# Layer-0 attention: one mask matmul per maximum bank, and one context bank for two head groups

## The chip, the cores and the metric

The kernel runs on all 8 cores of one Trainium2 chip. No core talks to another: four cores share a batch item, each repeats the whole of layer 0 for it and computes two of its eight 128-token tiles of layer 1. The metric is the device time in microseconds of the slowest core.

## The reference, cut to what matters

Layer 0 is a stack of four attention layers (16 heads of width 8, 1024 tokens, model width 128) with a feed-forward part each; layer 1 is one attention (16 heads of 64) and a mixture of experts. The change touches the attention of layer 0:

```
q, k, v = (xn @ W.T + b) split in 16 heads of 8          # fp32
scores  = (q k^T + rel_shift((q + u) r^T)) * 8**-0.5
scores  = where(key > query, NEG, scores)
p       = softmax(scores)                                 # row maximum, exp, sum
ctx     = p v  (16 heads side by side);  a = ctx @ Wo.T + bo
```

## The kernel before

**Tiles.** A chunk `c` is 256 queries (`CW`), so there are `NC` = 4 chunks, and `NG` = 4 groups of `GH` = 4 heads. A unit `u` is one (layer, chunk, group): 64 units in all. A chunk sees the 2, 4, 6 or 8 key tiles (128 keys) up to its own diagonal.

**Steps of a unit.** `A` computes scores with queries on the partitions, to find each row's maximum: one or more items, each filling at most one PSUM bank of 512 columns (`a_items`, line 97). An item holds `n` heads of `w` keys; on the diagonal tile a further matmul with `bmask` as weights adds the mask (line 1092), once for each head. For chunks 0 and 2 some items hold 4 heads of 128 keys or 2 heads of 256; chunks 1 and 3 have only one head in each diagonal item. VectorE reduces each bank (line 1470). `MS`, `M`, `M2` split the maximum, transpose it and send it by DMA into two rows of `qst`. `B` computes scores with keys on the partitions (lines 1116 and, for the mask of two heads at once, 1122), ScalarE takes the exponential into `prob` (916). `PV` (line 1142) multiplies: the weights are 9 columns of `vst` (8 values of a head and a one, which gives the sum), the four heads of the group write to partitions 0, 32, 64 and 96 of the one bank `ctxb`, each an array tile of its own. After the unit's last key tile `E` (ScalarE, line 924) copies `ctxb` to `osb`, `T` transposes it with two fp32 matmuls (line 1151), and VectorE takes the reciprocal of the sums (1494) and multiplies into `att` (1497). The first `PV` of the next unit waits for `E`. After the fourth group come `X`, `O`, `N2`, `L2`, `F1`, `F2` of the chunk, and `N1`, `L1`, `Q`, `KV` of the next layer's chunk.

**Order.** Every engine runs its instructions in the order of `PLAN`. `in_order` (line 149) makes it greedily from a table of estimated durations and dependencies in `make_plan`, and from the hand-set constants above it (`URGENCY`, `HEAD_START`, `BY_CHUNK`, `CHUNK0`, `LAYER0`, `LAYER3`, `LINGER`, `STACK_IN`, `HOLD`). Three banks (`NBANK`) are used in turn by `A`, `M`, `T`, `X` and the dense steps; four `prob` buffers stand between `B` and `PV`. All DMAs of the attention are issued by SP in the same order.

**Start.** GpSimd writes constants (lines 792 to 807) before it takes up the first layer norm (816).

Of the kernel before, what the change touches and what calls it, by code (L numbers as in the profile page):

```python
# [19 lines left out]
ALU = mybir.AluOpType  # L20
# [3 lines left out]
P = 128  # L24
# [3 lines left out]
NT = S // P  # L28
TPC = 2
# [60 lines left out]

def split_engine(k):

    return "DVE" if k < 2 else "Pool"
# [16 lines left out]
URGENCY = {'A': 1.42, 'B': 1.76, 'PV': 2.79, 'T': 2.87, 'E': 0.46, 'M': 4.1, 'M2': 1.07, 'S': 0.56, 'EX': 2.51, 'TP': 2.43, 'CV': 2.8, 'XA': 2.13, 'XT': 2.64, 'UP': 2.24, 'DN': 0.85, 'ROUTE': 1.58, 'WT': 1.97, 'Y': 0.82}  # L110
FIRST = 0.461
FIRST_STEPS = ("N1", "L1", "Q", "KV", "S1T", "S1", "S1R", "S2", "S2R", "SW", "SR")
HEAD_START = {'T': 0.49, 'X': 0.47, 'O': 0.1, 'N2': 0.71, 'L2': 0.26, 'F1': 0.57, 'F2': 0.15, 'N1': 0.42, 'L1': 1.06, 'KV': 0.09, 'M': 0.13, 'E': 0.49, 'S': -0.36, 'EX': 0.21, 'CV': -0.06, 'XA': 0.31, 'XT': -0.3, 'UP': 0.35, 'DN': 0.04, 'ROUTE': -1.11, 'WT': -0.11, 'Y': -0.66}


BY_CHUNK = {'A': [0, 0, 0, 0], 'B': [0.01, 0, 0, 0], 'PV': [-0.21, 0, 0.02, 0.09], 'M': [0, 0, 0, 0], 'T': [0, -0.02, 0, 0], 'Q': [-0.0, 0.21, 0.39, 0], 'N1': [0, 0, 0.21, 0], 'F1': [0, 0.01, 0, 0], 'O': [0, 0.09, 0, 0]}
CHUNK0 = {'A': 0.0, 'B': 0.0, 'PV': 0.0, 'M': 0.0, 'M2': 0.0, 'MS': 0.0, 'E': 0.0, 'T': 0.0, 'X': 0.0, 'O': 1.07, 'N2': 0.0, 'L2': 0.0, 'F1': 0.0, 'F2': 0.0, 'N1': 0.0, 'L1': 0.0, 'Q': 0.0, 'KV': 0.0, 'S1': -2.21, 'S2': 0.0, 'S2R': 0.0, 'SW': 0.0, 'SR': 0.0}
LAYER0 = {'A': 0.0, 'B': 0.0, 'PV': 0.0, 'M': 0.0, 'M2': 0.0, 'MS': 0.0, 'E': 0.0, 'T': 0.0, 'X': 0.0, 'O': 0.0, 'N2': 0.0, 'L2': 0.0, 'F1': 0.0, 'F2': 0.0, 'N1': 0.0, 'L1': 0.0, 'Q': 0.0, 'KV': 0.0, 'S1': 1.2, 'S2': 0.0, 'S2R': 0.0, 'SW': 1.91, 'SR': 0.0}
LAYER3 = {'A': 0.0, 'B': 0.0, 'PV': 0.0, 'M': 0.0, 'M2': 1.11, 'MS': 3.63, 'E': 0.0, 'T': 0.0, 'X': 0.0, 'O': 0.0, 'N2': 0.0, 'L2': 0.16, 'F1': 0.0, 'F2': 0.0, 'N1': 0.0, 'L1': 0.0, 'Q': 0.0, 'KV': 0.0, 'S1': 0.0, 'S2': 0.0, 'S2R': 0.0, 'SW': 0.0, 'SR': 0.0}
LINGER = 0.01  # L120
STACK_IN = 4.0
ROW_IN = 1.92
HOLD = 0.2
# [86 lines left out]
def make_plan():  # L210
# [54 lines left out]
    for u, (l, c, g) in enumerate(UNITS):  # L265
# [18 lines left out]
        for st in range(keys_of(u)):  # L284
# [32 lines left out]
    for i in range(3):  # L317
        step(("LW", i), 4, [("PE", mm(128)), ("DVE", .2)], [("LW", i - 1) if i else ("T", 2 * NG), ("LOAD", 0)], "bank")
# [5 lines left out]
    step(("RAW",), 4, [("DGE", .6)], [("T", 3 * NC * NG)])  # L324
# [87 lines left out]
def build(nc, x_d, wall_d, vc_d, vb_d, wt_d, fb_d, ld_d, da_d, lu_d, ua_d, rot_d, pos_d,  # L412
# [3 lines left out]
    with ExitStack() as ctx:  # L416
# [11 lines left out]
        vst = sb("vst", [P, 2, NT, H0, HD0 + 1])  # L428
# [35 lines left out]
        rz = sb("rz", [P, ABUF, TPC, GH])  # L464
# [23 lines left out]
        q1 = f32_flat(vst[:, :], "u t h d")[:, 0:NP1 * CW].rearrange("p (n t) -> p n t", n=NP1)  # L488
# [302 lines left out]
        def _(pool):  # L791
# [4 lines left out]
            if fresh(pool, "pool_zero", 3):  # L796
# [7 lines left out]
            pool.memset(vst[:, :, :, :, HD0:HD0 + 1].rearrange("p u t h o -> p (u t h) o"), 1.0)\  # L804
                .then_inc(s("ones_set"), 1)
# [57 lines left out]
        def _(act):  # L863
# [12 lines left out]
            for step in PLAN:  # L876
# [41 lines left out]
                if kind == "E":  # L918
                    u = step[1]
                    if fresh(act, "context_done", STEP_PV[("PV", u, keys_of(u) - 1)] + 1):  # L920
                        act.wait_ge(s("context_done"), STEP_PV[("PV", u, keys_of(u) - 1)] + 1)
                    if u >= 2:
                        filled(act, ("T", u - 2))
                    act.activation(osb[:, u % 2, :], ctxb[:, 0:CW], ACT.Copy).then_inc(s("context_out"), 1)  # L924
# [90 lines left out]
        def _(pe):  # L1015
# [16 lines left out]
            for step in PLAN:  # L1032
# [32 lines left out]
                if kind == "A":  # L1065
# [12 lines left out]
                    for y in range(n):  # L1078
                        head = g * GH + first + y
                        out = b[:, y * w:(y + 1) * w]  # L1080
                        queries = qst[0:KDOT, c, head, x * P:(x + 1) * P]
                        if whole:
                            mm = pe.matmul(out[:, 0:whole].rearrange("p (j t) -> p j t", t=CW), queries,  # L1083
                                           kst[0:KDOT, l % 2, k0 // CW:(k0 + whole) // CW, head, :],
                                           start=True, stop=w > whole or not diagonal)
                        if w > whole:
                            mm = pe.matmul(out[:, whole:w], queries,  # L1087
                                           kst[0:KDOT, l % 2, (k0 + whole) // CW, head, 0:w - whole],
                                           start=True, stop=not diagonal)
                        if diagonal:  # L1090

                            mm = pe.matmul(out[:, w - P:w], bmask[:, :], identb[:, :], start=False, stop=True)  # L1092
                    mm.then_inc(s("bank_full"), 1)
                if kind == "M":
                    u = step[1]
                    if u == 0:
                        if fresh(pe, "ones_set", 3):
                            pe.wait_ge(s("ones_set"), 3)
# [26 lines left out]
                if kind == "PV":  # L1125
# [3 lines left out]
                    if st == 0:  # L1129
                        if u == 0:  # L1130
                            if fresh(pe, "context_zero", 1):
                                pe.wait_ge(s("context_zero"), 1)
                            if fresh(pe, "ones_set", 3):
                                pe.wait_ge(s("ones_set"), 3)
                        else:
                            if fresh(pe, "context_out", u):
                                pe.wait_ge(s("context_out"), u)
# [3 lines left out]
                    for r in range(GH):  # L1141
                        mm = pe.matmul(ctxb[32 * r:32 * r + HD0 + 1, CW - w:CW], vst[:, l % 2, st, g * GH + r, :],  # L1142
                                       prob[:, n % PBUF, r, 0:w], start=(st == 0), stop=(st == keys_of(u) - 1))
                    mm.then_inc(s("context_done"), 1)
                if kind == "T":
                    u = step[1]
                    if fresh(pe, "context_out", u + 1):
# [610 lines left out]
```

## Time and profile before

| | us |
|---|---|
| median of 3 runs | 862.99 |
| lowest, highest | 862.67, 928.87 |
| the profiled execution | 864.5 |
| its span (slowest core, core 1) | 862.7 |
| spans of the eight cores | 856.1 to 862.7 |

The profile is that of core 1. Its rows give busy times by engine and by group of instructions; a matmul's duration contains its latency, so back-to-back matmuls overlap in the records, and what one costs is better read from the chain of work that ended last or from the distance between starts. The layer-0 attention fills the stretch from 72 to 708 us; before it stand loading and the first chunks, after it layer 1.

### The profile page before, as it was taken

What the parts mean: (1) busy time and instruction counts of PE and PEld (TensorE: products, weight loads), DVE (VectorE), ACT (ScalarE), POOL (GpSimd) and SP (SyncE); (2) the same over time, 40 slices, a digit from 0 to 9 for tenths busy, and PEclk for the clock granted to TensorE, in tenths of its full rate; (3) what the DMA queues carried; (4) which work ended last, traced back from release to release, by engine and by line L of the source; (5) the groups of instructions that cost most, each with busy time, mean ns of one, the idle gap of its engine ahead of it and who ended that gap; (6) DMA issues with size and microseconds to landing.
All of it is one profiled execution on the core that took longest, in us unless ns stands there. A gap on an engine that the chain in (4) does not pass through costs nothing.

```text
span 862.7 us, 18303 instructions; the slowest of 8 cores (856.1 to 862.7 us)
## 1 busy us (share of the span) xinstructions
PE 784.6 (91%) x7450; PEld 517.2 (60%) x7450; DVE 586.1 (68%) x1433; ACT 501.7 (58%) x730; POOL 149.1 (17%) x296
## 2 busy tenths in 40 slices
PE   3659999999998999999997999999999999888898
PEld 2426556567665565666665556666665667556577
DVE  4758777876687777777786777678788434367543
ACT  2105556666656757566665656667656774566652
POOL 4222122212113321121223212112201001000000
PEclk9968999999999999999999999999999999999999
DMA  4763322302011402020122210220300201000021
GB/s 117 178 151 101 91 73 65 84 2 79 8 50 39 129 9 76 11 76 2 50 84 55 83 31 18 69 100 2 83 2 2 82 1 43 15 1 1 1 56 38
DMA packets 34515, 46.57 MB, mean 54 GB/s; under 512 B 5850, under 2 KB 30320, under 8 KB 31472
## 3 DMA queue, kind: packets, MB, share of 16 engines
q1 hardware_dynamic: 34432, 45.41, 19.2%
q8 instruction: 59, 0.97, 0.5%
q14 instruction: 24, 0.20, 0.1%
HBM read 35.56 MB, written 9.57 MB: 52 GB/s over the span
## 4 chain that ended last, share of the span: by engine, by line
PE 70%; DVE 17%; ACT 6%; DMA 2%; issue 2%; POOL 1%; SPq 1%; DVEq 0%; POOLq 0%; ACTq 0%
PE ctxb L1142 13%; PE scores L1116 12%; PE bank L1083 10%; DVE mxb L1470 5%; PE bank L1183 4%; PE scores L1173 3%; DVE mxa L1470 3%; PE scores L1122 3%; PE bank L1092 3%; PE bank L1324 2%; ACT prob L916 2%; DVE xn L1395 2%; PE scores L1299 2%; PE bank L1151 2%; PE bank L1053 2%
## 5 line engine op out<-in xcount | busy, mean ns | idle before, releaser
L916 ACT ACTIVATE prob<-scores 128x1024 f32<-128x1024 f32 x320 | 289.6, 937 | 168.6 <-PE scores L1116 95.4
L1470 DVE TENSOR_REDUCE mxa<-bank 128x1 f32<-128x512 f32 (+3 forms) x352 | 208.6, 634 | 54.0 <-PE bank L1092 53.0
L1083 PE MATMUL bank<-kst,qst 96*128 96x512 bf16 (+1 forms) x640 | 193.4, 346 | 17.5 <-DMA kst<-scr 7.6
L1116 PE MATMUL scores<-qst,kst 98*128 98x256 bf16 (+1 forms) x1280 | 188.1, 263 | 0.7 <-ACT prob L916 0.6
L1470 DVE TENSOR_REDUCE mxb<-bank 128x1 f32<-128x512 f32 x256 | 164.5, 682 | 33.2 <-PE bank L1083 32.8
L1142 PE MATMUL ctxb<-prob,vst 128*9 128x256 f32 (+1 forms) x2560 | 152.4, 359 | 0.0
L1116 PEld LDWEIGHTS scores<-qst,kst 98*128 98x128 bf16 x1280 | 118.4, 98 | 36.0 <-issue 4.6
L1083 PEld LDWEIGHTS bank<-kst,qst 96*128 96x128 bf16 x640 | 60.9, 99 | 78.0 <-issue 23.8
L1092 PE MATMUL bank<-identb,bmask 128*128 128x128 bf16 x512 | 101.4, 226 | 0.0
L1142 PEld LDWEIGHTS ctxb<-prob,vst 128*9 128x9 f32 x2560 | 55.0, 90 | 69.7 <-issue 29.9
L1122 PE MATMUL scores<-bmask,identb 128*128 128x256 bf16 x256 | 67.7, 278 | 0.0
L816 POOL TENSOR_SCALAR vare<-mv 128x2 f32<-128x2 f32 x40 | 10.1, 252 | 271.5 <-DVE mv L1389 271.4
L1092 PEld LDWEIGHTS bank<-identb,bmask 128*128 128x128 bf16 x512 | 51.9, 101 | 5.7 <-issue 0.3
L1087 PE MATMUL bank<-kst,qst 96*128 96x128 bf16 x256 | 48.1, 226 | 7.0 <-DMA kst<-scr 6.4
L842 POOL TENSOR_SCALAR mxs<-mxa 128x8 bf16<-128x8 f32 x64 | 15.9, 248 | 164.3 <-DVE mxa L1477 106.5
L924 ACT ACTIVATE osb<-ctxb 128x256 f32<-128x256 f32 x64 | 24.6, 384 | 32.9 <-PE ctxb L1142 32.8
L1400 DVE TENSOR_TENSOR h<-bank,h 128x256 f32<-128x256 f32 x32 | 13.6, 424 | 35.0 <-PE bank L1183 26.6
L1183 PE MATMUL bank<-wall,hid 128*128 128x128 f32 x256 | 33.6, 287 | 1.4 <-DVE mxa L1470 0.8
L1022 PE MATMUL bank<-ident,xn 128*128 128x128 f32 x72 | 15.9, 304 | 20.9 <-DVE xn L1395 19.0
L1183 PEld LDWEIGHTS bank<-wall,hid 128*128 128x128 f32 x256 | 31.4, 200 | 4.2 <-issue 2.3
L1173 PE MATMUL scores<-x2t,wall 128*128 128x256 f32 x128 | 31.7, 390 | 1.9 <-ACT x2t L869 1.6
L1087 PEld LDWEIGHTS bank<-kst,qst 96*128 96x128 bf16 x256 | 25.7, 101 | 12.1 <-DMA kst<-scr 6.7
(194 smaller groups left out, 1068.3 us busy)
## 6 DMA issues: line engine op xcount, KB each, us to landing
scr<-parts SPq DMA_DIRECT2D x48, 128.0 KB, 1.9
qst<-scr SPq DMA_DIRECT2D x16, 384.0 KB
qst<-scr SPq DMA_DIRECT2D x16, 256.0 KB
wall<-in_moe SPq DMA_DIRECT2D x14, 224.0 KB, 2.6
scr<-parts SPq DMA_DIRECT2D x48, 64.0 KB, 1.8
kst<-scr SPq DMA_DIRECT2D x16, 192.0 KB
wall<-in_wall SPq DMA_DIRECT2D x4, 576.0 KB, 5.2
qst<-scr SPq DMA_DIRECT2D x16, 128.0 KB
```

The lines of the kernel that those rows point to most:

```text
L916: act.activation(prob[:, e % PBUF, :, 0:w], scores[n % 2][:, :, 0:w], ACT.Exp, scale=SCALE0).then_inc(s("scores_free"), 1)
L924: act.activation(osb[:, u % 2, :], ctxb[:, 0:CW], ACT.Copy).then_inc(s("context_out"), 1)
L1053: mm = pe.matmul(b[:, x * CW:(x + 1) * CW], wall[:, l % 2, w:w + D], xt[:, k % 2, :], start=True, stop=True)
L1083: mm = pe.matmul(out[:, 0:whole].rearrange("p (j t) -> p j t", t=CW), queries, kst[0:KDOT, l % 2, k0 // CW:(k0 + whole) // CW, head, :], s ...
L1087: mm = pe.matmul(out[:, whole:w], queries, kst[0:KDOT, l % 2, (k0 + whole) // CW, head, 0:w - whole], start=True, stop=not diagonal)
L1092: mm = pe.matmul(out[:, w - P:w], bmask[:, :], identb[:, :], start=False, stop=True)
L1116: mm = pe.matmul(scores[n % 2][:, r, 0:w], kst[0:KMAX, l % 2, st // TPC, g * GH + r, st % TPC * P:(st % TPC + 1) * P], qst[0:KMAX, c, g * ...
L1122: mm = pe.matmul(scores[n % 2][:, r - 1:r + 1, 0:P], identb[:, :], bmask[:, :].unsqueeze(1).to_broadcast([P, 2, P]), start=False, stop=True)
L1142: mm = pe.matmul(ctxb[32 * r:32 * r + HD0 + 1, CW - w:CW], vst[:, l % 2, st, g * GH + r, :], prob[:, n % PBUF, r, 0:w], start=(st == 0), s ...
L1173: mm = pe.matmul(scores[n % 2][:, m, :], wall[:, k // NC % 2, W1 + m * P:W1 + (m + 1) * P], x2t[:, k % 2, :], start=True, stop=True)
L1183: mm = pe.matmul(b[:, x * P:(x + 1) * P], hid[:, m, x * P:(x + 1) * P], wall[:, k // NC % 2, W2 + m * P:W2 + (m + 1) * P], start=(m == 0), ...
L1470: ins = dve.tensor_reduce(out, bank_of(step)[:, 0:n * w].rearrange("p (h t) -> p h t", h=n), AX_X, ALU.max)
```

## The change

1. In an `A` item on the diagonal the mask is added by one matmul over all `n` heads of the bank (a strided output and a broadcast `identb`), after the heads' own matmuls. Only the first head's matmul carries `start`.
2. Heads are paired across two groups: `vst` holds for each pair the values and the one of the first head, nine zeros, and those of the second. `PV` now loads 18 columns: (values, zeros) for the even group, (zeros, values) for the odd one. Both groups of a pair accumulate in the same bank.
3. So `E` and `T` run once for each two units, and with them the wait of the first `PV`; the reciprocal takes 16 sums in one instruction, and two multiplies write `att`, one for each 128 queries.
4. GpSimd writes the zeros at the start. The columns of `Wv` and `bv` and the rows of `Wo` are permuted on the host.
5. The constants of the order and the dependencies in `make_plan` follow.

```diff
-URGENCY = {'A': 1.42, 'B': 1.76, 'PV': 2.79, 'T': 2.87, 'E': 0.46, 'M': 4.1, ...}
+URGENCY = {'A': 1.42, 'B': 1.89, 'PV': 2.79, 'T': 2.87, 'E': 0.46, 'M': 3.83, ...}
-LINGER = 0.01
-STACK_IN = 4.0
+LINGER = 0.03
+STACK_IN = 5.0
-HOLD = 0.2
+HOLD = 0.16
...
-            deps += [("E", u - 1)] if st == 0 and u else []
+            deps += [("E", u - 1)] if st == 0 and u and not g % 2 else []
...
-        step(("E", u), 0, [("ACT", .38)], [pvs[-1]] + ([("T", u - 2)] if u >= 2 else []))
-        step(("T", u), 1, [("PE", .22), ("DVE", .3)], [("E", u)], "bank")
+        if g % 2:
+            step(("E", u), 0, [("ACT", .38)], [pvs[-1]] + ([("T", u - 4)] if u >= 4 else []))
+            step(("T", u), 1, [("PE", .22), ("DVE", .5)], [("E", u)], "bank")
...
-        vst = sb("vst", [P, 2, NT, H0, HD0 + 1])
+        vst = sb("vst", [P, 2, NT, PAIRS, 3, SLOT])
...
-            pool.memset(vst[:, :, :, :, HD0:HD0 + 1].rearrange("p u t h o -> p (u t h) o"), 1.0)\
-                .then_inc(s("ones_set"), 1)
+            pairs = vst[:, :].rearrange("p u t h z d -> p (u t h) z d")
+            pool.memset(pairs[:, :, 0:3:2, HD0:HD0 + 1], 1.0).then_inc(s("ones_set"), 1)
+            pool.memset(pairs[:, :, 1, :], 0.0).then_inc(s("ones_set"), 1)
...
-                        if diagonal:
-
-                            mm = pe.matmul(out[:, w - P:w], bmask[:, :], identb[:, :], start=False, stop=True)
+                    if diagonal:
+
+                        mm = pe.matmul(b[:, 0:n * w].rearrange("p (y t) -> p y t", y=n)[:, :, w - P:], bmask[:, :],
+                                       identb[:, :].unsqueeze(1).to_broadcast([P, n, P]), start=False, stop=True)
...
-                        mm = pe.matmul(ctxb[32 * r:32 * r + HD0 + 1, CW - w:CW], vst[:, l % 2, st, g * GH + r, :],
-                                       prob[:, n % PBUF, r, 0:w], start=(st == 0), stop=(st == keys_of(u) - 1))
+                        both = vst[:, l % 2, st, g // 2 * GH + r, g % 2:g % 2 + 2, :].rearrange("p z d -> p (z d)")
+                        mm = pe.matmul(ctxb[32 * r:32 * r + 2 * SLOT, CW - w:CW], both,
+                                       prob[:, n % PBUF, r, 0:w], start=(st == 0 and not g % 2),
+                                       stop=(st == keys_of(u) - 1 and g % 2 == 1))
...
-                    dve.reciprocal(rz[:, u % ABUF], v[:, :, :, HD0]).then_inc(s("rz_ready"), 1)
...
-                    dve.tensor_tensor(
-                        att[:, k % 2, :, g * GH * HD0:(g + 1) * GH * HD0].rearrange("p t (h d) -> p t h d", h=GH),
-                        v[:, :, :, 0:HD0], rz[:, u % ABUF].unsqueeze(3).to_broadcast([P, TPC, GH, HD0]),
-                        ALU.mult).then_inc(free(step), 1)
...
+                    dve.reciprocal(z, v[:, :, :, :, HD0]).then_inc(s("rz_ready"), 1)
...
+                    for x in range(TPC):
+                        ins = dve.tensor_tensor(out[:, x], v[:, x, :, :, 0:HD0],
+                                                z[:, x].unsqueeze(3).to_broadcast([P, GH, 2, HD0]), ALU.mult)
+                    ins.then_inc(free(step), 1)
```

## Rows read from the trace of the kernel before

**Rows 1.** The page, parts 1 and 2: busy us, and tenths in 40 slices.
```profile
PE 784.6 (91%) x7450; PEld 517.2 (60%) x7450; DVE 586.1 (68%) x1433; ACT 501.7 (58%) x730; POOL 149.1 (17%) x296
...
PE   3659999999998999999997999999999999888898
```

**Rows 2.** Busy time by stretch: us, then each engine (instructions), granted clock, DMA.
```profile
0.00:72.00 72.00, 40.08 (x203) 27.15 (x204) 42.49 (x117) 12.76 (x19) 20.86 (x48) 0.86 0.59 145
72.00:708.00 636.00, 605.92 (x6220) 389.83 (x6217) 466.43 (x1097) 408.72 (x543) 125.63 (x243) 1.00 0.18 52
```

**Rows 3.** Chain that ended last, its shares by line in 72 to 708 us.
```profile
by line: PE ctxb L1142 18.0%; PE scores L1116 15.2%; PE bank L1083 12.9%; DVE mxb L1470 7.2%; PE bank L1183 4.5%; PE scores L1173 4.3%; DVE mxa L1470 3.8%; PE scores L1122 3.3%; PE bank L1092 3.2%; ACT prob L916 3.0%; PE bank L1151 2.6%; DV
```

**Rows 4.** Waits in 72 to 708 us: who waited for whom, us, times, longest.
```profile
PEld ctxb L1142 <- issue: 29.9, 123, 0.8
...
PEld bank L1151 <- ACT osb L924: 13.0, 33, 1.0
PEld bank L1083 <- DVE mxb L1470: 12.2, 30, 0.8
...
PEld bank L1083 <- DVE mxa L1470: 8.3, 24, 0.6
...
PE bank L1151 <- ACT osb L924: 4.1, 12, 0.8
```

**Rows 5.** Page, part 5: the mask matmuls of the maximum banks, whole span.
```profile
L1092 PE MATMUL bank<-identb,bmask 128*128 128x128 bf16 x512 | 101.4, 226 | 0.0
```

**Rows 6.** The chain in order of time, 355 to 367 us: start, us, what.
```profile
355.80 0.23 PE bank L1151 x2
...
363.35 0.11 PE scores L1122
363.46 0.06 PE bank L1087
363.51 0.06 PE bank L1092
363.57 0.06 PE bank L1087
363.63 0.06 PE bank L1092
...
363.92 1.68 PE ctxb L1142 x32
365.60 0.02 issue
365.62 0.39 ACT osb L924
366.01 0.04 issue
366.06 0.44 PE bank L1151 x2
```

**Rows 7.** Groups by line and shape, VectorE in 72 to 708 us: xcount | busy, mean ns | idle.
```profile
L1497 DVE TENSOR_TENSOR att<-bank,rz 128x64 f32<-128x64 f32 x63 | 14.1, 224 | 2.2
...
L1494 DVE RECIPROCAL rz<-bank 128x8 f32<-128x8 f32 x63 | 12.6, 199 | 10.2 <-PE bank L1151 9.9
```

**Rows 8.** Weight loads of 9 and of 64 columns: ns min/median/max, first and last start.
```profile
L1142 PEld LDWEIGHTS ctxb<-prob,vst x2560: 86/91/93, 72.2 to 707.7; 128*9 128x9 f32 x197
...
L1324 PEld LDWEIGHTS bank<-kst,qst x384: 132/137/179, 762.1 to 844.6; 128*64 128x64 f32 x192
```

**Rows 9.** Timeline of TensorE around a run of PV: start, us, engine, line.
```profile
310.79 0.38 PE L1083 MATMUL bank<-kst,qst 96*128 96x512 bf16 x1
311.09 1.70 PE L1142 MATMUL ctxb<-prob,vst 128*9 128x256 f32 x32
312.77 0.44 PE L1022 MATMUL bank<-ident,xn 128*128 128x128 f32 x2
```

**Rows 10.** Timeline of GpSimd at the start.
```profile
2.23 0.55 POOL L804 MEMSET vst<- 128x256 f32 x1
2.62 0.32 POOL L806 MEMSET wtp<- 128x202 bf16 x1
2.89 0.84 POOL L807 MEMSET mxs<- 128x896 bf16 x1
3.93 0.23 POOL L816 TENSOR_SCALAR vare<-mv 128x2 f32<-128x2 f32 x1 [0.20 <-DVE mv L1389]
```

More of the change, by code:

```diff
@@ L88, in keys_of @@
     return (UNITS[u][1] + 1) * TPC
+SLOT = HD0 + 1
+PAIRS = H0 // 2
 def split_engine(k):
@@ L317, in make_plan @@
     for i in range(3):
-        step(("LW", i), 4, [("PE", mm(128)), ("DVE", .2)], [("LW", i - 1) if i else ("T", 2 * NG), ("LOAD", 0)], "bank")
+        step(("LW", i), 4, [("PE", mm(128)), ("DVE", .2)], [("LW", i - 1) if i else ("T", 2 * NG + 1), ("LOAD", 0)], "bank")
     for c in range(NC):
@@ L323, in make_plan @@
     end = ("PV", len(UNITS) - 1, NT - 1)
-    step(("RAW",), 4, [("DGE", .6)], [("T", 3 * NC * NG)])
+    step(("RAW",), 4, [("DGE", .6)], [("T", 3 * NC * NG + 1)])
     step(("L2W",), 4, [("DGE", 3.0)], [end])
@@ L921, in _ @@
                         act.wait_ge(s("context_done"), STEP_PV[("PV", u, keys_of(u) - 1)] + 1)
-                    if u >= 2:
-                        filled(act, ("T", u - 2))
-                    act.activation(osb[:, u % 2, :], ctxb[:, 0:CW], ACT.Copy).then_inc(s("context_out"), 1)
+                    if u >= 4:
+                        filled(act, ("T", u - 4))
+                    act.activation(osb[:, u // 2 % 2, :], ctxb[:, 0:CW], ACT.Copy).then_inc(s("context_out"), 1)
                 if kind == "X":
@@ L1081, in _ @@
                         queries = qst[0:KDOT, c, head, x * P:(x + 1) * P]
+                        first_here = y == 0 or not diagonal
                         if whole:
@@ L1084, in _ @@
                                            kst[0:KDOT, l % 2, k0 // CW:(k0 + whole) // CW, head, :],
-                                           start=True, stop=w > whole or not diagonal)
+                                           start=first_here, stop=w > whole or not diagonal)
                         if w > whole:
@@ L1088, in _ @@
                                            kst[0:KDOT, l % 2, (k0 + whole) // CW, head, 0:w - whole],
-                                           start=True, stop=not diagonal)
-                        if diagonal:
-                            mm = pe.matmul(out[:, w - P:w], bmask[:, :], identb[:, :], start=False, stop=True)
+                                           start=first_here, stop=not diagonal)
+                    if diagonal:
+                        mm = pe.matmul(b[:, 0:n * w].rearrange("p (y t) -> p y t", y=n)[:, :, w - P:], bmask[:, :],
+                                       identb[:, :].unsqueeze(1).to_broadcast([P, n, P]), start=False, stop=True)
                     mm.then_inc(s("bank_full"), 1)
@@ L1682 @@
     swapped = swap[by_place]
+    paired = np.arange(D).reshape(NG // 2, 2, GH, HD0).transpose(0, 2, 1, 3).reshape(-1)
     wq, wk = turned("Wq"), turned("Wk")
```

61 lines of the change are left out of this document (35 added, 26 removed).

## The prediction

> **What bounds the kernel now.** I read the page first: TensorE is busy 91% of the span, VectorE 68%, ScalarE 58%, and the slices show TensorE at nine tenths almost everywhere from the fifth slice on [rows 1]. Then the busy time by stretch, because the change touches only the attention of layer 0: of the 636 us from 72 to 708, TensorE is busy 605.9 and VectorE 466.4 [rows 2]. That says "TensorE", but a matmul's record contains its latency, so it doesn't say which of its instructions cost time. For this I read the chain that ended last. Its shares in that stretch go to TensorE's large groups, with 11.0% of VectorE's reductions (7.2 + 3.8) between them, and 3.0% of exponentials [rows 3]. So TensorE sets the pace, and now and then it waits for a bank that VectorE has still to reduce: its weight loads stood idle 12.2 and 8.3 us for that [rows 4]. A TensorE microsecond taken out here should mostly be a microsecond of the result; one taken off VectorE brings a fraction; one off ScalarE nothing, save where TensorE stands waiting for it.
>
> **The mask matmuls.** Per group and layer, chunks 0 and 2 each have one item of four heads and two items of two; the others have one head in each. So 3 + 2 = 5 mask matmuls fall away in each of 2 chunks, for 16 layer-groups: 160 of the 512 [rows 5]. Their record of 226 ns invites a sum of 36 us, and that is the trap: in the chain one stands for 0.06 us, as does the equally wide score matmul beside it [rows 6]. That is about what 128 columns take at 2.4 GHz (53 ns), and the merged matmul streams the same columns. What falls away is the rest, some 5 ns each: 160 x 0.005 = **0.8 us**. Bounds: 0, if the strided output costs as much, and 1.6 at 10 ns each.
>
> The Trainium skill (TensorE: Matmul & The Clock Gate, Back-to-back issue gap) gives pairs of weight load and matmul of 128 columns about 81 ns each in a stream. By an estimate from that page a removed one would bring 81 - 53 = 28 ns, 4.5 us for 160. The chain's pairs at 0.06 us do not bear that out [rows 6].
>
> **E and T once for two units.** 32 of the 64 `T` go. The chain holds 2.6% of 636 us = 16.5 us of them, for 63 steps [rows 3, 7], 0.26 us each: 32 x 0.26 = **8.4 us**. Bounds: 7.4 (0.23 us, the step at 355.80) and 14.1 (0.44, the step at 366.06) [rows 6]. Beside the streaming stands the wait for the copy of `ctxb`: in [rows 6] PV ends, the copy takes 0.39 us, and only then the transposes begin. Over the stretch the weight loads waited 13.0 us for it and TensorE itself 4.1 [rows 4]. Half of 4.1 is the lower bound (2.1), half of 17.1 the upper (8.5), as a wait of the load is partly covered by the matmul still running. I take **4.3 us**, a little nearer the lower. ScalarE loses 32 copies of 0.39 us, 12.5 us, which lie in its spare time otherwise.
>
> **VectorE's part.** A pair costs 2 x (199 + 224) = 846 ns now and about 199 + 2 x 224 = 647 ns then (the reciprocal has 16 elements instead of 8, a few ns) [rows 7]: 32 x 0.2 = 6.4 us off VectorE. Bounds 0 and 6.4; VectorE holds a good tenth of the chain and is 73% busy, so I take a quarter, **1.5 us**. In return the last evacuation before `X` takes 0.65 us instead of 0.42. Sixteen hand-overs times 0.23 would be 3.7 us if none had cover; other chunks' work covers most: **+1.0**.
>
> **The wide weights.** PV's streaming is the same: 256 columns of `prob`, whatever the number of weight columns. Loads of 9 columns take 91 ns and of 64 take 137 [rows 8]: 0.84 ns a column, so 18 columns take about 7.5 ns more. A run of four key tiles takes 1.68 us from first start to the next group's start [rows 9]; 3.5 full steps at 0.43 (an estimate: 4 x 256 columns at 2.4 GHz) are 1.5, and the rest is the opening and closing of the run, so within it the loads lie under the previous matmuls. The work that hides them is 0.2 us of streaming per set of four loads (0.1 in the half-wide last step) against 4 x 15 ns. Exposed are the openings, 123 seen by the waits [rows 4]: 123 x 0.0075 = **+0.9 us**, 3.7 if all four loads of each show. With no cover at all: 2560 x 7.5 ns = 19.2 us.
>
> **Fewer openings.** The first PV of an odd unit no longer waits for a copy, so runs can join across a pair. Each run costs about 0.2 us around it: in [rows 9] 512 columns, 0.21 us by 4 x 0.053, begin 0.30 before PV, so 0.09 before, and as much after. Between 0 and 32 joins, 0 to 6.4 us: **1.5**, since four `prob` buffers limit a run to four tiles anyway.
>
> **The start.** GpSimd gets 1152 more elements to write before its first layer norm step. 896 took 0.84 us, and the strided 256 took 0.39 from start to start [rows 10]: 1.1 to 1.8 us. Its idle time before line 816 was 0.20, so 0.9 to 1.6 us of the first layer norm, which heads everything, is late: **+1.2**. Queued behind it are the layer norms of the other chunks, and so SP's first writes and reads of the stacked operands. In the permuted weights nothing has another size.
>
> **The order.** Constants change too, and with them SP's queue: loads, `SW`, `SR` and the maximum rows go in another order. No row prices this. TensorE's idle time bounds it: 636 - 605.9 = 30.1 us in the stretch and 72 - 40.1 = 31.9 before it [rows 2]. I put it at 0 with both signs in the range.
>
> **Sum.** -0.8 - 8.4 - 4.3 - 1.5 + 1.0 + 0.9 - 1.5 + 1.2 = -13.4 us. Against the profiled span 862.7 that is 849.3; the execution's 864.5 is 1.8 above its span, and the median of the runs 0.3 above it. Against the median: **849.6 us**, 1.6% less.
>
> **Rivals.**
>
> *A, VectorE takes the place.* TensorE runs ahead and waits for banks instead. For it: 11% of the chain already lies in reductions [rows 3]. Against it: VectorE idles 170 us of the stretch [rows 2]. It decides if the waits for banks, 20.5 us on the loads, grow by more than half of what TensorE saves. Then only VectorE's 6.4 us stay: 863 - 6.4 = **856.6**.
>
> *B, the order pays.* Runs of PV join wherever they can (6.4 instead of 1.5) and a tenth of the 62 us of idle time goes with it: 849.6 - 4.9 - 3 = **841.7**. For it: a copy and its transposes are the narrowest link of a short unit. Against it: the other waits don't hang on `ctxb`.
>
> *C, the wide loads lie open (the slower side).* If a tile of the array can't take its next 9 + 9 columns while it works, each of the 2560 loads shows 7.5 ns: 849.6 - 0.9 + 19.2 = **867.9**. It decides at 5.5 ns a load (14.3 / 2560). Against it: the tight run of [rows 9].
>
> *D, the order costs.* An early load or a hand-over of layers ends up behind something else. A quarter of the idle time of both stretches again is 15.5 us: **865**.
>
> *E, the strided mask write is slow.* The 96 merged matmuls (32 of 512 columns, 64 of 256) stream 32,768 columns, 13.7 us at 2.4 GHz. At half speed the time is 849.6 + 13.7 = **863**, no change. The row against it: line 1122 writes two separated runs of 128 already, in 0.11 us [rows 6], which is full speed for 256 columns. The Trainium skill (PSUM — Partial Sum Buffer, Specifications) says that any non-contiguous access slows matmuls significantly; by that rule this rival would be the forecast, and the trace disagrees for runs of 128.
>
> **How the numbers follow.** Forecast, 844 to 855: 0.42. A 0.17, B 0.20, C 0.05, D 0.12, E 0.04. The likeliest is the forecast: 849.6. Leaving out a tenth on either side, the range goes from a little beyond B, 839, to between A and C, 862. Two per cent is about what can be told from no change here; it lies at 845.7 and 880.3. Faster by more: nearly all of B and a fifth of the forecast, 0.28. Slower by more: only the far tails of C and D, 0.03. Within: 0.69.
>
> **What would show it.** Line 1151 with 64 instead of 128 records, and about 1.3% of the stretch in the chain; the waits of TensorE for `osb` halved. Line 1092's busy time falling by tens of us while the time falls by one: right for the mask step. Loads of 18 columns at about 98 ns, and a run of four key tiles still 1.7 us: right for cover; 1.9 would be C. The first `vare` at about 5.1 instead of 3.93. The attention's end at about 695 instead of 708. Waits for reductions well above 20.5 us would be A. The prediction is wrong if the stretch keeps its length although these counts fall, or if it shrinks by more than 20 us, which these parts can't give.

## The result, and the profile after

| | before | after |
|---|---|---|
| median of the runs | 863.27 us | 853.04 us |
| range of the comparable runs | 862.67 to 863.55 | 852.24 to 854.24 |
| span of the profiled execution (slowest core) | 862.7 us | 850.5 us |
| TensorE busy, instructions | 784.6 us, 7450 | 777.2 us, 7226 |
| PV's runs in issue order (stretches of consecutive `PV` steps on TensorE) | 147 | 165 |

The ratio is 0.9881, interval 0.9862 to 0.99: 10.2 us, 1.2% less. The forecast was 849.6, so the gain fell short of the 13.4 us of its sum by 3.2. The last row was counted in the order of TensorE's steps that each kernel writes. In some executions the cores of one die run at a lower granted clock and the whole takes some per cent longer (928.87 us once, for the kernel before): ratios and intervals leave those out, medians here and below do not.

The page of the changed kernel, busy time and tenths in 40 slices, which answer to [rows 1]:

```profile
PE 777.2 (91%) x7226; PEld 501.3 (59%) x7226; DVE 577.9 (68%) x1401; ACT 487.7 (57%) x696; POOL 150.4 (18%) x297
...
PE   3679989999989999999999999999999999889898
...
L1102 PE MATMUL bank<-identb,bmask 128*128 128x128 bf16 (+2 forms) x352 | 88.3, 251 | 0.0
```

512 mask matmuls became 352 and the 160 that left took only 13 us of record with them (101.4 in [rows 5]), since those that stayed are longer. The attention's stretch of [rows 2], here on core 7, which is the slowest of this execution:

```profile
72.00:708.00 636.00, 606.15 (x5990) 381.61 (x5988) 456.28 (x1068) 400.88 (x518) 126.69 (x242) 1.00 0.18 51
```

TensorE is as busy as before over the 636 us (606.2 and 605.9), with 230 instructions fewer, because what follows layer 0 now begins inside that stretch. Its idle time is 29.9 us where it was 30.1. The chain's shares by line for 72 to 708 us, against [rows 3]:

```profile
by line: PE ctxb L1156 19.0%; PE scores L1127 16.3%; PE bank L1093 13.9%; DVE mxb L1487 4.8%; PE scores L1188 4.2%; PE bank L1198 4.0%; DVE mxa L1487 3.9%; PE scores L1133 3.4%; PE bank L1102 3.2%; PE bank L1062 2.1%; ACT prob L925 2.0%; PE
```

VectorE's reductions hold 8.7% instead of 11.0%, PV, scores and maximum matmuls more. So TensorE decides more often, not less: in the changed kernel rival A did not come. `T` has dropped off the printed part of the line. The waits of the same stretch, against [rows 4]:

```profile
PEld ctxb L1156 <- ACT prob L925: 19.7, 59, 0.8
...
PEld bank L1173 <- DVE att L1519: 10.1, 16, 1.5
PEld bank L1093 <- DVE mxa L1487: 9.8, 27, 0.5
...
PEld bank L1093 <- DVE mxb L1487: 9.0, 23, 0.8
...
PE bank L1173 <- DVE att L1519: 4.7, 6, 1.3
...
PEld bank L1166 <- ACT osb L933: 4.1, 10, 0.6
```

The wait of `T` for the copy fell from 13.0 us (33 times) to 4.1 (10 times), and TensorE's own from 4.1 to 0.5 us. Waits for banks stand at 18.8 us (20.5 before). Two others have grown: PV's loads wait 19.7 us for exponentials (4.5 on core 7 before), and `X` waits 10.1 + 4.7 us for `att` (7.1 + 1.5 on core 7 before). The instructions on the tiles `osb` and `ctxb`:

```profile
L1166 PE MATMUL bank<-ident,osb x64: 270/273/332, 71.7 to 698.5; 128*128 128x128 f32 x64
```

```profile
L1156 PEld LDWEIGHTS ctxb<-prob,vst x2560: 93/98/124, 63.5 to 697.2; 128*18 128x18 f32 x197
```

The timelines around a run of PV and at GpSimd's start, which answer to [rows 9, 10]:

```profile
366.30 1.71 PE L1156 MATMUL ctxb<-prob,vst 128*18 128x256 f32 x32
367.94 0.61 PE L1127 MATMUL scores<-qst,kst 98*128 98x256 bf16 x4
```

```profile
2.61 1.17 POOL L814 MEMSET vst<- 128x1152 f32 x1
...
4.75 0.23 POOL L825 TENSOR_SCALAR vare<-mv 128x2 f32<-128x2 f32 x1
```

Loads of 18 columns take 98 ns against 91 in [rows 8], and a run of four key tiles takes 1.64 us to the next group's start against 1.68: the wider loads lie under the streaming. The zeros push the first `vare` from 3.93 to 4.75 us (the median of the cores from 4.00 to 4.75).

### The profile page after: what moved, and what is told of

It is laid out like the page before. It is cut to its first block, busy times and chain, and to the rows that moved or that the text cites. A ratio compares the mean times of both kernels' runs of the same rounds, so it can differ in the third digit from the quotient of the medians.

```text
span 850.5 us, 17717 instructions; the slowest of 8 cores (846.5 to 850.5 us)
## 1 busy us (share of the span) xinstructions
PE 777.2 (91%) x7226; PEld 501.3 (59%) x7226; DVE 577.9 (68%) x1401; ACT 487.7 (57%) x696; POOL 150.4 (18%) x297
## 3 DMA queue, kind: packets, MB, share of 16 engines
q1 hardware_dynamic: 34432, 45.41, 19.7%
## 4 chain that ended last, share of the span: by engine, by line
PE 73%; DVE 14%; ACT 5%; issue 3%; POOL 2%; SPq 1%; DMA 1%; DVEq 0%; POOLq 0%; ACTq 0%
PE ctxb L1156 14%; PE scores L1127 13%; PE bank L1093 11%; DVE mxb L1487 4%; PE bank L1198 3%; PE scores L1188 3%; DVE mxa L1487 3%; PE scores L1133 3%; PE bank L1339 3%; PE bank L1102 3%; PE bank L1062 2%; PE scores L1314 2%; ACT prob L925 2%; PE bank L1245 2%; PE bank L1234 1%
## 5 line engine op out<-in xcount | busy, mean ns | idle before, releaser
L1487 DVE TENSOR_REDUCE mxa<-bank 128x1 f32<-128x512 f32 (+3 forms) x352 | 207.9, 633 | 53.6 <-PE bank L1102 52.6
L1093 PE MATMUL bank<-kst,qst 96*128 96x512 bf16 (+1 forms) x640 | 189.9, 346 | 9.1 <-DVE nm L1504 2.2
L1487 DVE TENSOR_REDUCE mxb<-bank 128x1 f32<-128x512 f32 x256 | 163.7, 681 | 38.1 <-PE bank L1093 37.3
L1156 PE MATMUL ctxb<-prob,vst 128*18 128x256 f32 (+1 forms) x2560 | 158.0, 361 | 1.7 <-ACT prob L925 1.6
L1093 PEld LDWEIGHTS bank<-kst,qst 96*128 96x128 bf16 x640 | 59.0, 99 | 77.8 <-issue 26.8
L1156 PEld LDWEIGHTS ctxb<-prob,vst 128*18 128x18 f32 x2560 | 57.1, 97 | 74.5 <-issue 27.7
L1102 PE MATMUL bank<-identb,bmask 128*128 128x128 bf16 (+2 forms) x352 | 88.3, 251 | 0.0
L825 POOL TENSOR_SCALAR vare<-mv 128x2 f32<-128x2 f32 x40 | 10.1, 252 | 260.5 <-DVE mv L1404 260.4
L1097 PE MATMUL bank<-kst,qst 96*128 96x128 bf16 x256 | 41.7, 224 | 0.6 <-DVE mxb L1487 0.4
L1102 PEld LDWEIGHTS bank<-identb,bmask 128*128 128x128 bf16 x352 | 35.3, 100 | 4.4
L1198 PEld LDWEIGHTS bank<-wall,hid 128*128 128x128 f32 x256 | 29.9, 192 | 5.0 <-ACT prob L925 2.1
L836 POOL TENSOR_TENSOR h<-h,vb 128x256 f32<-128x256 f32 x32 | 23.2, 725 | 50.7 <-DVE xn L1410 33.0
L1031 PEld LDWEIGHTS bank<-ident,xn 128*128 128x128 f32 x72 | 7.9, 146 | 39.3 <-DVE xn L1410 28.0
```

The lines of the kernel that those rows point to most:

```text
L1031: mm = pe.transpose(b[:, x * P:(x + 1) * P], src[:, t, :], ident[:, :])
L1097: mm = pe.matmul(out[:, whole:w], queries, kst[0:KDOT, l % 2, (k0 + whole) // CW, head, 0:w - whole], start=first_here, stop=not diagonal)
L1102: mm = pe.matmul(b[:, 0:n * w].rearrange("p (y t) -> p y t", y=n)[:, :, w - P:], bmask[:, :], identb[:, :].unsqueeze(1).to_broadcast([P, n ...
L1156: mm = pe.matmul(ctxb[32 * r:32 * r + 2 * SLOT, CW - w:CW], both, prob[:, n % PBUF, r, 0:w], start=(st == 0 and not g % 2), stop=(st == ke ...
L1198: mm = pe.matmul(b[:, x * P:(x + 1) * P], hid[:, m, x * P:(x + 1) * P], wall[:, k // NC % 2, W2 + m * P:W2 + (m + 1) * P], start=(m == 0), ...
L1487: ins = dve.tensor_reduce(out, bank_of(step)[:, 0:n * w].rearrange("p (h t) -> p h t", h=n), AX_X, ALU.max)
```

## Experiments

Times are medians. The ratio is to the kernel before, run between them on the same chip.

**One part at a time on the kernel before, in its own order.**

*mask_only*: the kernel before with the merged mask matmul alone.

```diff
-                            mm = pe.matmul(out[:, w - P:w], bmask[:, :], identb[:, :], start=False, stop=True)
+                        mm = pe.matmul(b[:, 0:n * w].rearrange("p (y t) -> p y t", y=n)[:, :, w - P:], bmask[:, :],
+                                       identb[:, :].unsqueeze(1).to_broadcast([P, n, P]), start=False, stop=True)
```

> The kernel before with one edit: one mask matmul for all heads of a maximum bank. Same constants, same order. 160 matmuls and weight loads fewer, the same columns. Theory 1 (only the columns cost): 862.2 to 863.3, at most 1 us less than before. Theory 2 (each removed matmul costs the 28 ns of the estimate from the TensorE page, or its share of the chain, 60 ns): 4.5 to 9.6 us less, 853 to 858.5. Theory 3 (the strided write is slow): 865 or more.

864.09 us, ratio 1.0009 [0.9994, 1.0023]. Taking 160 instructions off the engine that is 91% busy brings nothing that can be seen: by the interval it is 0.5 us less at most, so zero lies inside and the term of 0.8 us just outside.

*wide_only*: the kernel before with 18 columns of values as PV's weights (a head and its neighbour, with a zeroed pad behind the last). The second nine rows of each result are computed and read by nobody.

```diff
-        vst = sb("vst", [P, 2, NT, H0, HD0 + 1])
+        vst = sb("vst", [P, 2, NT, H0 + 1, HD0 + 1])
...
-                        mm = pe.matmul(ctxb[32 * r:32 * r + HD0 + 1, CW - w:CW], vst[:, l % 2, st, g * GH + r, :],
+                        both = vst[:, l % 2, st, g * GH + r:g * GH + r + 2, :].rearrange("p z d -> p (z d)")
+                        mm = pe.matmul(ctxb[32 * r:32 * r + 2 * HD0 + 2, CW - w:CW], both,
```

> The kernel before, but PV loads 18 columns of weights (its head's nine and the next head's nine, whose results nobody reads); the order is that of before. Theory 1 (the load lies under the previous matmul, only the opening of a run shows it): 0.9 to 3.7 us more than before, and four matmuls still start 0.22 us after the four before them. Theory 2 (the array can't take the next columns while it works): up to 19 us more, 0.23 us.

863.39 us against 863.57, ratio 1.0001 [0.9987, 1.0014]. The loads are as long as in the changed kernel by their median and cost nothing that can be seen:

```profile
L1144 PEld LDWEIGHTS ctxb<-prob,vst x2560: 93/98/100, 70.2 to 704.9; 128*18 128x18 f32 x197
```

Rival C (19 us) is excluded, and so are the 3.7 us of four open loads at each opening. The interval goes from 1.1 us less to 1.2 more, so the term of 0.9 is neither shown nor excluded.

*paired_before_order*: all of the change's steps, but in the list of the kernel before, with the `E` and `T` of even units struck out of it (`make_plan` and the constants are those of before).

```diff
-PLAN = make_plan()
+PLAN = [s for s in make_plan() if s[0] not in ("E", "T") or s[1] % 2]
```

> The changed kernel's steps (one mask matmul, pairs, zeros) in the order of the kernel before, step by step, with E and T of the even units taken out and nothing moved: 147 runs of PV. This is what the sum of the prediction was made for, which put the order at 0. Theory 1 (the terms of the sum hold, and the changed kernel lost 3 us by its 18 more runs of PV): 849 to 851. Theory 2 (every order fits one set of steps, and the pairing without a new order disturbs it as the old constants did): 865 or more. Theory 3 (the terms are half as large, as double_t says of the transposes, and the new order won the rest): 855 to 860.

858.99 us against 862.35, ratio 0.9957 [0.9943, 0.9971]: 3.7 us by the ratio. This is the change without its re-planning, and it is a quarter of what was forecast for it. The waits on core 7 from 60 to 720 us point to the reason; first the kernel before, then this one:

```profile
PEld bank L1022 <- DVE xn L1395: 13.7, 20, 1.5
PEld bank L1151 <- ACT osb L924: 13.2, 34, 1.0
PEld bank L1083 <- DVE mxb L1470: 12.2, 30, 0.8
...
PEld bank L1158 <- DVE att L1497: 7.1, 15, 0.7
```

```profile
PEld bank L1030 <- DVE xn L1409: 15.7, 23, 1.5
PEld bank L1092 <- DVE mxb L1486: 13.8, 34, 0.8
...
PEld bank L1172 <- DVE att L1518: 9.7, 16, 0.9
...
PEld bank L1165 <- ACT osb L932: 8.1, 23, 0.9
```

The wait for the copy fell by 5.1 us, and those for the layer norm, the reductions and `att` rose by 2.0 + 1.6 + 2.6 = 6.2 in its place (all of the weight loads). TensorE arrives earlier at things that other engines have not finished. The chain's shares from 72 to 708 us say the same:

```profile
by line: PE ctxb L1155 17.9%; PE scores L1126 14.6%; PE bank L1092 12.6%; DVE mxb L1486 8.0%; PE bank L1197 4.4%; DVE mxa L1486 4.3%; PE scores L1187 4.2%; PE scores L1132 3.2%; PE bank L1101 3.0%; ACT prob L924 2.8%; DVE xn L1409 2.5%; iss
```

The reductions hold 12.3% of it, where they held 11.0: in the order of before, some of rival A's mechanism did come. The 32 `T` that left were 7.4 us of streaming alone, at the 0.23 us of the shorter one in [rows 6]; 3.7 us of the whole change reached the end.

**One part undone in the changed kernel.**

*sep_masks*: separate mask matmuls again, all else as after.

```diff
-                        mm = pe.matmul(b[:, 0:n * w].rearrange("p (y t) -> p y t", y=n)[:, :, w - P:], bmask[:, :],
-                                       identb[:, :].unsqueeze(1).to_broadcast([P, n, P]), start=False, stop=True)
+                            mm = pe.matmul(out[:, w - P:w], bmask[:, :], identb[:, :], start=False, stop=True)
```

> The changed kernel with a mask matmul for each head again, the order unchanged. Theory 1 (only columns cost): 853 to 854. Theory 2 (a removed matmul is worth 28 to 60 ns): 857.5 to 863.

854.23 us, 0.9886 [0.9871, 0.9902]: 1.2 us above the changed kernel by the medians, 0.4 by the ratios, with intervals that overlap. With mask_only from the other side: something from 0 to 2 us that no run tells from 0. Rival E (13.7 us) is excluded. The chain of the changed kernel shows the same, a merged mask of 512 columns and then one of 256:

```profile
353.64 0.22 PE bank L1102
...
354.08 0.11 PE bank L1102
```

0.22 us for four runs of 128 and 0.11 for two, the 0.06 apiece of [rows 6]. The Trainium skill (PSUM — Partial Sum Buffer, Specifications) says that any non-contiguous access slows matmuls significantly; these writes, in separated runs of 128 columns, did not show it.

*double_t*: every `T` of the changed kernel transposes twice, the first time into an unused part of its bank: 64 transposes more, without a copy or a wait more.

```diff
+                    for x in range(TPC):
+                        pe.transpose(b[:, CW + x * P:CW + (x + 1) * P], osb[:, u // 2 % 2, x * P:(x + 1) * P], ident[:, :])
```

> The changed kernel; T transposes osb twice, the first time into the half of its bank that nobody reads: 64 more transposes in 32 steps, no more copies, waits or bank uses. Theory 1 (streaming only: 0.22 to 0.27 us a step): 7.0 to 8.6 us more, 860 to 862. Theory 2 (what a T costs is mainly the wait for the copy and the bank): 2 to 5 us more.

856.31 us, 0.9914 [0.99, 0.9928]: 3.3 us, 0.10 us a step (2.8 us by the ratios, whose intervals just touch). What a step costs TensorE itself stands in its timeline:

```profile
360.36 0.41 PE L1166 MATMUL bank<-ident,osb 128*128 128x128 f32 x2
360.61 0.38 PE L1168 MATMUL bank<-ident,osb 128*128 128x128 f32 x2
360.83 0.38 PE L1127 MATMUL scores<-qst,kst 98*128 98x256 bf16 x2
```

The added pair takes 0.22 us from start to start, 7.0 us in 32 steps, of which 3.3 reached the end. The busy time of 72 to 708 us on core 7:

```profile
72.00:708.00 636.00, 609.53 (x6048) 387.14 (x6049) 456.69 (x1069) 399.65 (x517) 126.70 (x242) 1.00 0.18 51
```

TensorE's idle time went from 29.9 to 26.5 us: the other half of the added work fitted into waits. So about half of what was added counts; for work taken away, paired_before_order's 3.7 us is of the same size, but it holds all parts of the change.

*split_runs*: a 32-column bf16 matmul over the whole array, into an unused part of the context's bank, ahead of each of the 155 `PV` that follow another `PV`. It closes and opens the run of PV once more each time.

```diff
+                    here = PE_ORDER.index(step)
+                    if PE_ORDER[here - 1][0] == "PV" and (st or u % 2):
+                        pe.matmul(ctxb[:, CW:CW + 32], identb[:, :], identb[:, 0:32], start=False, stop=False)
```

> The changed kernel with a matmul of 32 columns of the whole array, into columns of the context bank that nobody reads, ahead of each PV that follows another (155 places): PV's runs become 320 instead of 165. Theory 1 (to leave and to open a run costs some 0.2 us): 155 x 0.2 = 31 us and 155 x 0.02 of streaming, so 880 to 890. Theory 2 (the gaps seen around a run are the latency of what stands beside it, and no cost): 856 to 862.

883.56 us, 1.023 [1.0216, 1.0245]: 30.5 us, 0.197 us for each of 155. The timeline shows what it costs in its place:

```profile
316.27 0.63 PE L1161 MATMUL ctxb<-prob,vst 128*18 128x256 f32 x8
316.83 0.19 PE L1158 MATMUL ctxb<-identb 128*128 128x32 bf16 x1
316.95 0.63 PE L1161 MATMUL ctxb<-prob,vst 128*18 128x256 f32 x8
```

From one `PV` to the next it is 0.68 us here, of which its streaming is 0.43 (the prediction's estimate for a full step): 0.25 above it, in all 155 places alike on core 7. The same 155 pairs of `PV` in the changed kernel start 0.02 us above their streaming. So the split takes 0.235 us of TensorE's time, 36 us in all, and 30.5 of them, 0.197 each, reach the end: five sixths, where of the doubled transposes it was half. What a TensorE microsecond is worth depends on where in the order it stands. The prediction's 0.2 us around a run was about right. The price contains the small matmul itself: 0.013 us of streaming (32 columns at 2.4 GHz, an estimate) and whatever of its weight load of 128 columns lies open; no run adds the same matmul without a change of tiling. The Trainium skill (TensorEngine Tiling (Array Packing), Key Properties) says that a change of tiling mode drains TensorE; 0.235 us is what leaving and coming back took here, with that matmul.

*late_zeros*: the zeros are written right behind `MS` of unit 0 (at 53.5 us on core 7), after the first layer norms.

```diff
-            pool.memset(pairs[:, :, 1, :], 0.0).then_inc(s("ones_set"), 1)
...
+                if step == ("MS", 0):
+                    pool.memset(pairs[:, :, 1, :], 0.0).then_inc(s("ones_set"), 1)
```

> The changed kernel; GpSimd writes the zeros only ahead of its first maximum step, where it waits anyway, instead of before the first layer norm. Theory 1 (the zeros hold up the first layer norm by 0.9 to 1.6 us, and that reaches the end): 851.4 to 852.2. Theory 2 (the loads of the start cover it): no change, 853.

853.96 us, 0.9882 [0.9862, 0.9902]: no gain that can be seen. The first `vare` came at 3.91 us again instead of 4.75 (median of the cores), but the attention's last copy ended no earlier (698.0 us against 697.2). An effect as small as the term's 1.2 us stays inside the noise of the two intervals.

**The order.** The constants and the dependencies together make a new list of all steps; even an unchanged constant meets other steps.

*before_new_order*: the kernel before with the constants of the changed one (158 runs of PV).

```diff
-LINGER = 0.01
-STACK_IN = 4.0
+LINGER = 0.03
+STACK_IN = 5.0
...
```

> The kernel before with the new constants of the order and nothing else: 158 runs of PV instead of 147. Theory 1 (the new constants do nothing by themselves or cost their 11 runs): 863 to 867. Theory 2 (the new order is the better one, whatever the kernel): 855 to 861.

866.85 us, 1.0044 [1.0027, 1.0061]: 3.3 us slower by its median. The constants aren't better as such.

*old_order*: the changed kernel with the constants of before (146 runs of PV), the same lines the other way round.

> The changed kernel with both edits, but with the constants of the order of before. 146 runs of PV instead of 165. Theory 1 (each run costs 0.2 us, and 19 more of them is what the prediction missed): 849 to 851, below the changed kernel's 853. Theory 2 (the new constants win back elsewhere more than the runs cost): 853 to 860.

897.22 us, 1.0385 [1.0364, 1.0405]. *pair_old_order*, the same with separate masks also:

> The changed kernel with a mask matmul for each head and with the constants of the order of before: the pairing of two groups alone. By the plan PV runs in 146 runs (before: 147). Theory 1 (the pairing brings the whole gain, and the new order adds nothing): 850 to 853. Theory 2 (the new order is needed for the gain, since the old constants were set for other steps): 856 to 862.

898.83 us, 1.0414 [1.0394, 1.0435]. Both lie far above every theory that was put down for them. So the change with constants that weren't set for it is 33 us slower than the kernel before (by the ratio), and with others 10 faster. Two things make it so. The first is the new plan itself: on core 7 the attention's last copy of `ctxb` ends at 722.0 us, against 698.1. TensorE runs short of work there, and then its clock falls to its lower level, 1.2 GHz:

```profile
153.00:157.00 4.00, 2.12 (x11) 0.73 (x10) 3.39 (x8) 0.00 (x0) 0.54 (x4) 1.00 0.86 220
157.00:164.00 7.00, 6.34 (x29) 3.49 (x28) 5.12 (x11) 1.79 (x2) 0.56 (x3) 0.51 0.13 25
540.00:543.00 3.00, 1.22 (x7) 0.63 (x7) 1.49 (x7) 0.00 (x0) 1.26 (x6) 0.97 0.38 107
543.00:550.00 7.00, 5.04 (x30) 3.53 (x34) 2.26 (x6) 2.61 (x3) 0.00 (x0) 0.52 0.41 114
```

2.12 of 4 us busy, then 7 us at a granted clock of 0.51; later 1.22 of 3, then 7 us at 0.52. Over its whole attention, 72 to 722 us, this core's granted clock is 0.98 and TensorE idle for 38.2 us; in the changed kernel, 72 to 698, it is 1.00 and 29.6. By an estimate from that, up to 0.02 x 650 = 13 us of the 24 are the clock, and 9 the idle time. The chain in between names a row of reductions (`mxa` L1487 x4, 2.43 us) with nothing beside them. The second is in layer 1, below. What can be said is that the order alone decides over more than all of the steps together.

*unpaired_new_order*: the reverse of paired_before_order. The changed kernel's list, into which each even unit's `E` and `T` are put back (the copy behind its last `PV`, the transposes at least two TensorE steps later); merged masks, 9 columns.

```diff
-PLAN = make_plan()
+def with_even_units(plan):
...
+    for step in plan:
+        out.append(step)
+        waiting = [(u, n - (step[0] in PE_STEPS)) for u, n in waiting]
+        while waiting and waiting[0][1] <= 0 and not open_maximum(out):
+            out.append(("T", waiting.pop(0)[0]))
+        if step in last:
+            out.append(("E", last[step]))
+            waiting.append((last[step], 2))
...
+PLAN = with_even_units(make_plan())
```

> The changed kernel without the pairing: 9 columns of weights, a copy and a T for each unit, reciprocal and multiply as before, no zeros at the start; the order is that of the changed kernel step by step (165 runs of PV), with E of the even units right behind their last PV and T two to nine steps of TensorE later, as before. So the difference to the changed kernel is the pairing in one fixed order. Theory 1 (the terms of the prediction: transposes 8.4, wait for the copy 4.3, VectorE 1.5, less 1.2 for the zeros, 0.9 and 1.0): 11 us above the changed kernel, 862 to 867. Theory 2 (double_t showed 3.3 us for the transposes' streaming, so the pairing in a fixed order is worth little and the old order was simply worse for it): 856 to 860.

883.38 us, 1.0232 [1.0212, 1.0251]: 30 us above the changed kernel, where the terms of the prediction had made it 11. Its waits, core 7, 60 to 720 us, and below them those of the changed kernel:

```profile
PEld ctxb L1168 <- ACT osb L948: 13.7, 15, 2.3
PEld bank L1177 <- ACT osb L948: 11.6, 20, 2.2
PE ctxb L1168 <- ACT osb L948: 9.4, 12, 2.0
...
PE bank L1177 <- ACT osb L948: 4.4, 7, 2.0
```

```profile
PEld bank L1166 <- ACT osb L933: 4.5, 11, 0.6
```

39 us of waits for the copy (4.5 + 0.5 + 0.3 in the changed kernel), 23 of them by `PV` itself: the first `PV` of the odd unit stands behind the evacuation of the even one, up to 2.3 us long. The changed kernel has no wait of `PV` for it of 2 us or more in all, nor has the kernel before, whose list puts other work there. So in this list the dependency that the shared context bank takes away is worth more than the work it saves. (The insertion is mine and a planner would place these steps better, so 30 us is the price in this list, not the worth of pairing. That the unpaired kernel could not be given an order as good is not shown: its own order with the new constants takes 866.85 us, but they were not set for it.)

*linger*: the changed kernel with a stronger pull to stay with the kind of step in hand (123 runs of PV instead of 165).

```diff
-LINGER = 0.03
+LINGER = 0.15
```

> The changed kernel with LINGER 0.15 instead of 0.03 and nothing else: the order stays longer with one tiling, 123 runs of PV instead of 165. Theory 1 (each run costs 0.2 us and nothing else moves): 42 x 0.2 = 8.4 us less, 844.6. Theory 2 (longer runs make the maxima and exponentials wait, and the order is tuned as a whole): 853 or more.

882.41 us, 1.0225 [1.0207, 1.0242], 29 us slower although 42 openings less should bring 42 x 0.197 = 8.3. Core 7, 60 to 720 us, first linger, then the changed kernel:

```profile
PEld ctxb L1156 <- ACT prob L925: 19.4, 50, 0.8
...
PEld bank L1093 <- DVE mxa L1487: 17.6, 49, 0.8
PEld bank L1093 <- DVE mxb L1487: 16.3, 38, 0.8
...
PEld scores L1127 <- ACT prob L925: 8.7, 20, 0.8
```

```profile
PEld ctxb L1156 <- ACT prob L925: 19.7, 59, 0.8
...
PEld bank L1093 <- DVE mxa L1487: 11.5, 32, 0.5
...
PEld bank L1093 <- DVE mxb L1487: 9.0, 23, 0.8
...
PEld scores L1127 <- ACT prob L925: 2.2, 7, 0.6
```

The loads of the maximum matmuls wait 33.9 us for their banks instead of 20.5. This fits maximum items that come bunched, faster than VectorE reduces them. But ScalarE is late as well: the loads of the score matmuls wait 8.7 us for exponentials instead of 2.2, and from 72 to 708 us these hold 5.3% of the chain instead of 2.0%, the reductions 11.1% instead of 8.7. Few openings and evenly spread work for the other engines pull against each other; the changed kernel's plan pays for 18 openings more than before and is still faster. The 29 us were not divided between the two.

**Where the new constants gain.** In the profiled executions, by the median of the eight cores, the last copy of `ctxb` ends at 703.1 us in the kernel before, 699.3 in paired_before_order, 711.6 in before_new_order and 697.2 in the changed kernel. What follows it takes 154.1, 155.7, 151.4 and 151.4 us. So the new constants, which set layer 1's order too, bring about 3 us behind the attention, and bring them to the unpaired kernel as well.

No version beat the changed kernel.

## Why the prediction was right or wrong

**Size and sign, right; composition, half wrong.** The time lies 3.4 us above 849.6. But the steps were forecast to bring 13.4 us and the order nothing; measured, the steps in the order of before bring 3.7 us (0.43%), and the order brings the rest, from ratio 0.9957 to 0.9881, 6.6 us (each ratio is sure to 0.15 or 0.2%). That the sum came near is partly luck.

- **"A TensorE microsecond taken out here should mostly be a microsecond of the result"**: this premise failed. It was read from the chain's shares ([rows 3]; over the whole span TensorE holds 70% of the chain). Added streaming came through at 3.3 of 7.0 us (double_t), though added changes of tiling at 30.5 of 36 (split_runs); removing 7.4 us of streaming and 5.1 us of waits brought 3.7, everything else of the change included (paired_before_order). The chain names TensorE wherever it is late; that another engine is about to be late on many of these pieces is what the waits suggest that grew when `T` left.
- **E and T once for two units**: the term of 8.4 + 4.3 us was oversized. The counts behind it came as said (64 records instead of 128; the load's wait down 5.1 us in the same order, 8.9 in the new one). All parts together made 3.7 us in the old order, and the wait turned into waits for `xn`, `mxb` and `att`.
- **VectorE's part**: the reciprocal of 16 elements takes 247 ns, not "about 199", and a product 218:

```profile
L1519 DVE TENSOR_TENSOR att<-bank,rz 128x64 f32<-128x64 f32 x64 | 11.3, 218 | 1.1
L1513 DVE RECIPROCAL rz<-bank 128x16 f32<-128x16 f32 x32 | 7.9, 247 | 8.2 <-PE bank L1166 8.0
```

  A pair costs 247 + 2 x 218 = 683 ns instead of 846, so 5.2 us came off VectorE in 32 pairs where 6.4 were expected. The **hand-over** of +1.0 was too low as a wait: `X` waited 10.1 + 4.7 = 14.8 us for `att`, against 7.1 + 1.5 = 8.6 in the kernel before (core 7). How much of either reached the end was not taken apart.
- **Mask matmuls, 0.8**: small, as said, but no run tells it from 0 (0.5 at most by mask_only, 0.4 by sep_masks' ratio), and the warning against the record's 36 us was the useful part.
- **Wide loads, 0.9**: 98 ns was right, cover was right, and the openings don't show (0.1 by the ratio, give or take 1.2).
- **Fewer openings, -1.5**: wrong in sign. The price of 0.2 us held (0.197 at the end), the count did not: 18 runs more, +3.5 us at that price. The step assumed the old order with joins. In the order of before not one came (147 runs in paired_before_order too), and the plan made anew changes over more often.
- **The start, +1.2**: the first `vare` came 0.8 us late, but late_zeros shows nothing of it at the end; 1.2 us would be hard to see there.
- **"The order ... I put it at 0"**: the second failure. It is worth -6.6 us here, +3.3 on the unpaired kernel and some +38 (897.22 - 858.99) with the paired steps and the constants of before. Against the same steps in the order of before, the attention ends 2.1 us earlier (699.3 to 697.2) and what follows it is 4.3 us shorter (155.7 to 151.4). So most of what the order is worth lies outside the stretch that the prediction counted, and some 3 us of it come to the unpaired kernel too. Which steps make it, and whether some of that work was only moved ahead of the attention's end, was not isolated.
- **Rivals.** B said that the order pays, and it does, but by other means: no joins. C and E are excluded. A did not come in the changed kernel (waits for banks 18.8 us instead of 20.5); in the order of before it came in part, with the reductions' share of the chain up and 858.99 us near its 856.6. D is what the same steps do with the constants unchanged, far beyond its 15.5 us bound: the idle time of the kernel before bounds what an order can gain, not what a new one can lose.
- **The attention's end**: 695 was forecast from 708; on that core (core 1) the last copy of `ctxb` ended at 698.2 instead of 708.5 us. But this core had been the latest: by the cores' medians it is 697.2 instead of 703.1, 5.9 us where 13 were forecast.

## What to carry to other kernels

Where three engines are 57 to 91% busy, work taken off the busiest one may count for much less than its time: doubling a small step in place is a cheap way to estimate that factor before summing removed work. The factor belongs to the step and its place (half for the transposes here, five sixths for the openings). When steps leave a planned schedule, price the step in the frozen order and the new plan by itself; an order tuned for the one set of steps can be worth more, with either sign, than the steps (here 3.7 against 6.6, and 38 the wrong way). Ask of a shared buffer not only what work it saves but which dependency it takes away, and see that the order uses it. And see where in the kernel a new order gains: here more of it lay behind the changed part than in it.

## What the runs showed of the hardware

- **Changing between the four-tile PV and whole-array matmuls takes 0.235 us for the pair of changes, a 32-column matmul between them included** (155 in split_runs; 0.197 each at the end), whereas 256 mask matmuls instead of 96 for the same columns, inside a stream of the same kind, cost 0 to 2 us in all (sep_masks, mask_only).
- **The clock falls in the middle of layer 0.** In old_order TensorE ran at its lower level for about 7 us after each of the sparse stretches shown (busy 2.12 of 4 us, and 1.22 of 3), so an order that starves it pays twice. On core 7 the changed kernel has only one stretch at the lower level between 72 and 698 us, behind a wait for weights (7.43 us of `vb<-in_vb` in the chain, from 100.51 on):

```profile
105.00:115.00 10.00, 7.68 (x61) 4.81 (x61) 5.18 (x15) 3.63 (x6) 1.85 (x4) 0.83 0.61 188
```

- **A granted clock of 0.81 through layer 1.** In old_order's profiled execution six of eight cores had it from about 751 us to the end, and in pair_old_order's all eight from about 754. Core 6, and core 2, which was spared:

```profile
780.00:800.00 20.00, 19.86 (x162) 13.42 (x160) 11.74 (x40) 11.40 (x27) 0.00 (x0) 0.81 0.00 1
```

```profile
780.00:800.00 20.00, 18.38 (x168) 12.23 (x170) 13.80 (x52) 13.16 (x32) 0.00 (x0) 1.00 0.01 2
```

  Their spans are 893.8 and 874.6 us with the attention's end at 723.2 and 720.5, so of the 43 us between this execution's span and the changed kernel's (850.5) some 17 are this clock (19.2 - 2.7) and the rest is the order with what it did to the clock before. 0.81 is neither of the two levels. The Trainium skill (TensorE: Matmul & The Clock Gate, Part 1: The HAM clock gate) describes a peak-current limiter that takes a whole die to 13/16 once three of its cores run dense matmuls. The value agrees; that it takes the whole die does not, since two cores of die 0 had it and two had not. The changed kernel runs this part of layer 1 at 1.00 (core 7, from 760 us on), and why an order in layer 0 should call the limit up stays open.
